# Padded and paced loads, whole-row scratch, and bilinear maps made four images at a time

**Profiler page.** The page is one execution under the profiler, slowest core; times in us unless marked ns, Lnnn a source line. Parts: engine busy times, 40 slices in busy tenths (PEclk is TensorE's granted clock), DMA queues, the critical chain, the costliest instruction groups (busy, mean ns, idle before and its releaser), DMA issues.

```text
span 1053.7 us, 17173 instructions
## 1 busy us (share of the span) xinstructions
PE 826.9 (78%) x6260; PEld 601.6 (57%) x6261; DVE 669.8 (64%) x1453; ACT 407.9 (39%) x710; POOL 207.1 (20%) x239
## 2 busy tenths in 40 slices
PE   0266999999999999818899445698989966159997
PEld 0143665666666665606767324576677746159997
DVE  1268999999888889326888687356566554313332
ACT  0054554567555565003444356234344332012321
POOL 1011132211123212011010254311121101421111
PEclk9999999999999999957999756558786675569999
DMA  5100000010000000140400000012221220221120
GB/s 147 47 24 16 16 16 16 16 31 17 16 17 16 16 1 16 38 172 29 184 29 29 27 28 28 14 30 34 32 37 29 34 30 1 60 75 53 45 56 9
DMA packets 54365, 40.43 MB, mean 38 GB/s; under 512 B 47035, under 2 KB 50697, under 8 KB 53910
## 3 DMA queue, kind: packets, MB, share of 16 engines
q1 hardware_dynamic: 52099, 35.63, 13.0%
q0 software_dynamic: 1984, 3.85, 1.2%
q10 hardware_dynamic: 228, 0.22, 0.1%
HBM read 31.56 MB, written 12.56 MB: 42 GB/s over the span
## 4 chain that ended last, share of the span: by engine, by line
PE 59%; DVE 16%; DMA 10%; issue 6%; SPq 5%; POOL 2%; ACT 2%; DVEq 0%; POOLq 0%; ACTq 0%
PE psum L566 15%; PE psum L577 6%; PE psum L895 6%; PE psum L646 4%; PE psum L906 4%; DMA rel_scratch<-se 4%; SPq L363 4%; DMA wstem<-in_stem_rows 4%; PE psum L542 3%; PE psum L531 3%; PE psum L795 2%; PE psum L807 2%; PE psum L652 2%; POOL slots_in L508 1%; PE psum L551 1%
## 5 line engine op out<-in xcount | busy, mean ns | idle before, releaser
L566 PE MATMUL psum<-wmapT,hpix 126*96 126x400 f32 x512 | 193.1, 518 | 7.9 <-issue 4.9
L1237 DVE TENSOR_TENSOR wmapT<-wmapT,tentx 126x800 f32<-126x800 f32 (+1 forms) x128 | 147.6, 1153 | 6.5 <-DVE wmapT L1228 0.5
L566 PEld LDWEIGHTS psum<-wmapT,hpix 126*96 126x96 f32 x512 | 78.6, 165 | 81.2 <-issue 73.8
L957 ACT ACTIVATE wmapT<-pall,pixneg 126x800 f32<-126x800 f32 (+1 forms) x128 | 116.7, 952 | 0.0
L415 POOL PARTITION_BROADCAST pall<-wdcn x16 | 46.4, 2898 | 326.4 <-issue 251.3
L577 PE MATMUL psum<-wdcn,samp 96*104 96x192 f32 (+1 forms) x512 | 87.2, 329 | 3.4 <-DVE samp L1241 3.4
L577 PEld LDWEIGHTS psum<-wdcn,samp 96*104 96x104 f32 (+1 forms) x512 | 82.2, 170 | 6.6 <-DVE samp L1241 5.4
L531 PE MATMUL psum<-wstem,xcol 49*126 49x96 f32 x512 | 41.3, 308 | 54.4 <-DVE wstem L1194 45.2
L1228 DVE TENSOR_SCALAR wmapT<-wmapT 126x800 f32<-126x800 f32 (+1 forms) x128 | 81.9, 640 | 0.9 <-ACT wmapT L957 0.9
L531 PEld LDWEIGHTS psum<-wstem,xcol 49*126 49x126 f32 x512 | 35.6, 212 | 66.3 <-DVE wstem L1194 44.8
L927 ACT ACTIVATE leak<-psum 126x384 f32<-126x384 f32 x64 | 27.9, 488 | 116.2 <-PE psum L531 116.2
(11 more groups left out here) (219 smaller groups left out, 1505.5 us busy)
## 6 DMA issues: line engine op xcount, KB each, us to landing
xcol<-in_xcol SPq DMA_DIRECT2D x32, 189.0 KB, 3.3
w<-in_e_w SPq DMA_DIRECT2D x1, 4656.0 KB
w<-in_e_w SPq DMA_DIRECT2D x1, 4608.0 KB
rel_scratch<-se SPq DMA_DIRECT2D x16, 248.6 KB
slots_in<-in_empty SPq DMA_DIRECT2D x1, 3860.0 KB
xg<-slots_in SPq DMA_DIRECT2D x20, 193.0 KB, 2.4
rel<-rel_scratch SPq DMA_DIRECT2D x64, 31.7 KB
wdcn<-in_dcn_w SPq DMA_DIRECT2D x1, 1152.0 KB
```

The lines of the kernel that those rows point to most:

```text
L566: m = mm(samp_ps[b % 2][:C1, 0:TAPS * POS], hpix[t % 3][:, b, k, :], wmapT[t % 2][:, k, b, :, :], start=(k == 0), stop=(k == NK - 1))
L957: nc.scalar.activation(wmapT[t % 2][:n, k, b, :, :], pall[t % 2][:n, 0, b, :, :], ACT.Abs, bias=pixneg[:n, 1 + k:2 + k]).then_inc(absy_rea ...
L1237: v.tensor_tensor(w, w, tentx[:n, b, :, :], ALU.mult).then_inc(map_ready, 1)
```

**Starting point.**

| what | before |
| --- | --- |
| median of three runs | 1056.28 us |
| profiled execution: its time, its span | 1055.67 us, 1053.7 us |
| TensorE matmul busy in the span | 826.9 us (78%) |
| VectorE, ScalarE, GpSimd busy | 669.8, 407.9, 207.1 us |
| 250 to 290 us: TensorE, VectorE, ScalarE busy, granted clock | 40.00, 35.38, 26.74 of 40 us, 1.00 |
| 800 to 840 us: the same | 36.20, 25.77, 15.28 of 40 us, 0.71 |
| quantiser weights, two loads of 576 KB: median from issue to landing | 8.1 us |
| slot reads, 20 of 193 KB: the same | 2.4 us |

**Task.**

```python
def tokenizer(x):                     # x: 64 images, 3 x 84 x 84
    h = leaky_relu(batchnorm(conv2d(x, stem_w, stem_b, 4)))      # 96 x 21 x 21
    offset = conv2d(h, off_w, off_b, 4)                          # 16 taps x (y, x) per position
    h = deform_conv(h, offset, dcn_w, dcn_b)                     # bilinear samples at shifted taps
    return leaky_relu(batchnorm(h, ...)).reshape(B, C, 16).transpose(0, 2, 1)

h = concatenate([cls_tok, tokenizer(x)], 1)      # 64 x 17 tokens x 192
h = h + attn0(layernorm(h))                      # 12 heads, normed queries and keys
h = h + quantized_ffn(layernorm(h))
h = h + attn1(layernorm(h))                      # scores + q . rel_emb[clip(s - t, -16, 16) + 16]
h = h + moe(layernorm(h))                        # 8 experts, the best one per token
```

**Change tried.** Four things change in one diff. Loads of 113 and 97 rows are padded to 128 or split into 96 and 1, the parameters are loaded during the tokenizer's fifth tile and the experts' weights expert by expert during the first attention. Each step of a map is one operation of 1,600 columns for all four images in place of two of 800, and the stem's second half and the order on ScalarE and VectorE move. The fold of the second batch norm and the centring of the first query weights run earlier. The scratch takes and gives whole rows of 600 scores in place of 33 of every 50.

```diff
-        wstem = sb("wstem", [64 + 49, C1], scope=tk)
-        bn1 = sb("bn1", [64 + 49, 4, C1], scope=tk)
+        wstem = sb("wstem", [128, C1], scope=tk)
+        bn1 = sb("bn1", [128, 4, C1], scope=tk)
...
-        bn2 = sb("bn2", [C1 + 1, 5, D], scope=tk)
+        bn2 = sb("bn2", [128, 5, D], scope=tk)
...
+            def load_weights():
+                for dst, name in weights:
+                    src = bcast(name, dst)
+                    if dst.shape[0] == KC + 1:
+                        sp.dma_start(dst[0:KC], src[0:KC]).then_inc(S["wt_in"], 16)
+                        sp.dma_start(dst[KC:KC + 1], src[KC:KC + 1]).then_inc(S["wt_in"], 16)
+                    else:
+                        sp.dma_start(dst[:], src).then_inc(S["wt_in"], 16)
...
                 spread_positions(t)
-            for dst, name in weights:
-                sp.dma_start(dst[:], bcast(name, dst)).then_inc(S["wt_in"], 16)
-
-            sp.dma_start(xs.rearrange("(j p) d -> j p d", p=128),
-                         bass.AP(io["empty"].tensor, 0, [[0, NS], [ROW, 128], [1, ROW]])).then_inc(S["rows_in"], 16)
+                if t == 4:
+                    load_weights()
+                if t == 8:
+                    sp.dma_start(xs.rearrange("(j p) d -> j p d", p=128),
+                                 bass.AP(io["empty"].tensor, 0, [[0, NS], [ROW, 128], [1, ROW]])).then_inc(S["rows_in"], 16)
...
-            for dst, name in ((w1, "e_w1"), (w2, "e_w2"), (eb2, "e_b2")):
-                sp.dma_start(dst[:], io[name]).then_inc(S["moe_in"], 16)
+            sp.dma_start(eb2[:], io["e_b2"]).then_inc(S["moe_in"], 16)
+            sp.dma_start(w1[KC:KC + 1], io["e_w1"][KC:KC + 1]).then_inc(S["moe_in"], 16)
+            for e in range(E):
+                sp.wait_ge(S["hattn_ready"], 2 * e + 1)
+                sp.dma_start(w1[0:KC, e, :, :], io["e_w1"][0:KC, e, :, :]).then_inc(S["moe_in"], 16)
+                sp.dma_start(w2[:, e, :, :], io["e_w2"][:, e, :, :]).then_inc(S["moe_in"], 16)
...
-                    sp.dma_start(view(scr[bass.ds(t, 1), :], [[H * NREL, TT], [NREL, H], [1, NREL]], whole=True),
-                                 view(se[u][:], [[TOK + NREL, H], [1, NREL]], TOK)).then_inc(qr_out[u], 16)
+                    sp.dma_start(view(scr[bass.ds(t, 1), :], [[RW, TT], [1, RW]], whole=True),
+                                 view(se[u][:], [[1, RW]])).then_inc(qr_out[u], 16)
...
-                                     view(scr[bass.ds(t, 1), :], [[H * NREL - 1, TOK], [NREL, H], [1, TOK]],
-                                          i * TOK * H * NREL + TOK - 1, whole=True)).then_inc(rel_in[u], 16)
+                                     view(scr[bass.ds(t, 1), :], [[RW - 1, TOK], [TOK + NREL, H], [1, TOK]],
+                                          i * TOK * RW + 2 * TOK - 1, whole=True)).then_inc(rel_in[u], 16)
...
             def sample(t, b, k0, k1):
                 if k0 == 0:
-                    pe.wait_ge(map_ready, MAPS * t + NK * (b // HALF) + NK)
+                    pe.wait_ge(map_ready, NK * t + NK)
...
                     sample(t, 0, 0, NK)
                 if new:
+                    stem(f, 1)
...
                     turn_stem(f, 0)
...
                 if old:
                     dcn(t)
-                if f + 1 < NT:
-                    stem(f + 1, 1)
...
-            def distance_y(t, q, k):
+            def distance_y(t, k):
...
-                nc.scalar.activation(wmapT[t % 2][:n, k, b, :, :], pall[t % 2][:n, 0, b, :, :], ACT.Abs,
+                nc.scalar.activation(wmapT[t % 2][:n, k, :, :, :], pall[t % 2][:n, 0, :, :, :], ACT.Abs,
...
-            def weights_out(t, q, k):
+            def weights_out(t, k):
...
-                w = wmapT[t % 2][:n, k, b, :, :]
-                v.tensor_tensor(w, w, tentx[:n, b, :, :], ALU.mult).then_inc(map_ready, 1)
+                w = wmapT[t % 2][:n, k, :, :, :]
+                v.tensor_tensor(w, w, tentx[:n, :, :, :], ALU.mult).then_inc(map_ready, 1)
```

More of the change, by code:

```diff
@@ L104, in build @@
         clsmat = sb("clsmat", [TT, D], scope=tk)
-        wstem = sb("wstem", [64 + 49, C1], scope=tk)
-        bn1 = sb("bn1", [64 + 49, 4, C1], scope=tk)
-        inv1 = sb("inv1", [64 + 49, C1], scope=tk)
-        shift1 = sb("shift1", [64 + 49, C1], scope=tk)
+        wstem = sb("wstem", [128, C1], scope=tk)
+        bn1 = sb("bn1", [128, 4, C1], scope=tk)
+        inv1 = sb("inv1", [128, C1], scope=tk)
+        shift1 = sb("shift1", [128, C1], scope=tk)
         woff = sb("woff", [C1, TAPS, 2 * TAPS], scope=tk)
         wdcn = sb("wdcn", [C1 + 1, TAPS, D], scope=tk)
-        bn2 = sb("bn2", [C1 + 1, 5, D], scope=tk)
+        bn2 = sb("bn2", [128, 5, D], scope=tk)
         inv2 = sb("inv2", [C1 + 1, D], scope=tk)
@@ L271, in build @@
         y_out = [sem(f"y_out{q}") for q in range(4)]
-        MAPS = 2 * NK
-        HALF = IPT // 2
         stem_ps = [bank[2], bank[3]]
@@ L289, in build @@
                    (tidx, "tidx"), (wr, "router"), (tokid, "tokid")]
-        NW = len(weights)
+        NW = len(weights) + sum(dst.shape[0] == KC + 1 for dst, _ in weights)
+        NMOE = 2 * E + 2
         quant = [(raw1, "f_w1"), (raw2, "f_w2"), (alw1, "f_aw1"), (alw1c, "f_aw1c"), (alw2, "f_aw2"),
@@ L294, in build @@
         NL = len(late) + 2
-        NQ = IPT * (TOK * H * NREL)
+        RW = H * (TOK + NREL)
+        NQ = TT * RW
         scr = nc.dram_tensor("rel_scratch", [NT, NQ], F32).ap()
@@ L412, in broadcast_positions @@
                 if t >= 2:
-                    pool.wait_ge(absy_ready, MAPS * (t - 1))
+                    pool.wait_ge(absy_ready, NK * (t - 1))
                 for n, xy in enumerate((1, 0)):
@@ L585, in front_and_back @@
                 if new:
+                    stem(f, 1)
+                    if f == 0:
+                        pe.wait_ge(par_in, 16 * NPAR)
                     turn_stem(f, 0)
@@ L603, in front_and_back @@
                 if f + 1 < NT:
+                    if f == 0:
+                        pe.wait_ge(ones_ready, 4)
                     stem(f + 1, 0)
                 if old:
+                    if t == 0:
+                        pe.wait_ge(par_ready, 3)
                     dcn(t)
-                if f + 1 < NT:
-                    stem(f + 1, 1)
             pe.wait_ge(par_ready, 1)
-            pe.wait_ge(ones_ready, 4)
+            pe.wait_ge(ones_ready, 2)
             stem(0, 0)
-            stem(0, 1)
-            pe.wait_ge(par_in, 16 * NPAR)
             front_and_back(-2)
@@ L617, in _ @@
             pe.wait_ge(pool_const, 6)
-            pe.wait_ge(par_ready, 3)
             for t in range(NT):
@@ L877, in _ @@
             m.then_inc(S["rk_ready"], 1)
-            pe.wait_ge(S["moe_in"], 48)
+            pe.wait_ge(S["moe_in"], 16 * NMOE)
             pe.wait_ge(S["owner_ready"], 1)
@@ L939, in offsets_out, with distance_x @@
                                      view(off_ps, [[G2, IPT], [IPT * G2, G2], [1, G2]]), ACT.Copy).then_inc(off_evac, 1)
-            def distance_x(t, q):
-                if q == 0:
-                    act.wait_ge(pall_ready, 2 * t + 1)
+            def distance_x(t):
+                act.wait_ge(pall_ready, 2 * t + 1)
                 if t > 0:
-                    act.wait_ge(map_ready, MAPS * (t - 1) + NK * q + NK)
-                b = slice(HALF * q, HALF * q + HALF)
-                nc.scalar.activation(tentx[:, b, :, :], pall[t % 2][:PK, 1, b, :, :], ACT.Abs,
+                    act.wait_ge(map_ready, NK * t)
+                nc.scalar.activation(tentx[:], pall[t % 2][:PK, 1, :, :, :], ACT.Abs,
                                      bias=pixneg[:, 0:1]).then_inc(absx_ready, 1)
-            def distance_y(t, q, k):
-                if q == 0 and k == 0:
+            def distance_y(t, k):
+                if k == 0:
                     act.wait_ge(pall_ready, 2 * t + 2)
@@ L977, in front_and_map @@
                     dcn_out(t - 1)
+                if mapped:
+                    distance_x(m)
+                    distance_y(m, 0)
                 if new:
@@ L981, in front_and_map @@
                 if mapped:
-                    distance_x(m, 0)
-                    for k in range(3):
-                        distance_y(m, 0, k)
+                    distance_y(m, 1)
                 if new:
@@ L988, in front_and_map @@
                 if mapped:
-                    distance_y(m, 0, 3)
-                    distance_x(m, 1)
-                    distance_y(m, 1, 0)
+                    distance_y(m, 2)
                 if new:
@@ L995, in front_and_map @@
                 if mapped:
-                    distance_y(m, 1, 1)
+                    distance_y(m, 3)
                 if new:
                     offsets_out(f)
-                if mapped:
-                    distance_y(m, 1, 2)
-                    distance_y(m, 1, 3)
                 if f + 1 < NT:
@@ L1176, in root @@
                 return n
-            for u in range(2):
-                for r in range(2):
```

(79 more changed lines are left out.)

**Outcome.** Run time went down by 6.4%.

The kernel after took 986.42 us (median of four runs, 983.74 to 993.74) against 1055.99 us for the kernel before. The ratio is 0.9362, with a 95% interval from 0.9303 to 0.9421. The profiled execution took 986.08 us, with a span of 984.2 us.

What follows compares the result with a forecast made beforehand. It took one transfer to bound the first stretch and TensorE the tiles; the second attention waited for scores behind a write. Sum: 1056 - 38 + 10 - 8 - 22 = 998 us, range 970 to 1026.

Steps and rivals of the forecast that it cites:

- the stem's arrival: First stretch: padded to 128 rows, the stem's weights should arrive near 10 us instead of about 40 us into the run.
- the second fold: First stretch: the fold of the second batch norm was to wait for loads until about 22 us.
- the first sampling at 53 us: End of the first stretch: first sampling matmul near 53 us instead of 91.4 us, 38 us less, all on the path.
- bound by one transfer: First stretch: the stem's weights, 42.4 KB in 113 rows landing about 40 us into the run, were taken as its bound.
- a loop from the whole map over the first sampling and the stem's second half to the next map: Tiles: image 0 needs the whole map, the stem's second half follows its sampling; 0.7 us more per tile, 10 in all.
- VectorE's idle start: Tiles: VectorE was to idle some 3 us at each tile's start, as the stem's second half runs after image 0's sampling.
- the stretched step: Tiles: VectorE's last product, seemingly stretched by GpSimd's broadcast (1,751 ns in the 63-row form), was to come onto the path.
- The merged steps: Tiles: map steps at 1,600 columns, estimated 1.8 and 1.0 us, take 1.3 us off VectorE's 19.4 per tile, off the path.
- a wait of 7.0 us for the last parameter load and the centring: Between the stages: the wait goes as weights come eleven tiles earlier; with the centring about 8 us less.
- half of a wait of 42.6 us: Second attention: half of VectorE's wait for relative scores counted, 22 us, as TensorE is busy some 36 of 40 us.
- The write itself: Second attention: the scratch write, 7.04 us before, was put near 2.6 us as whole rows.

**Why the prediction was right, and where it was not.**

The forecast was 998 us in a range of 970 to 1026; measured were 986.4 us. The main cause of the measured 69.6 us is two waits for DMA that went: the slow loads ahead of the first sampling (38.3 us) and the scratch write in the second attention (35.9 us, of which the write alone gave 31.1 us).

**The first stretch: right in size, with two links wrong.** The forecast put the stem's arrival near 10 us, the second fold near 22 us and the first sampling at 53 us; they came at 6.2, 18.1 to 23.9 and 53.1 us. The fold was to wait for its loads until 22 us; it waited for none and started at 18.1 us, straight behind VectorE's step of the stem, so that 53 us came out to the microsecond is in part luck. The forecast also called the stretch bound by one transfer, the stem's weights, which was too narrow. With the stem's two loads alone padded on the old kernel, the first sampling went from 91.4 to 63.3 us. With only the second batch norm put back to 97 rows on the new one, it went from 53.1 to 64.8 us. So about 28 us are the stem's, and the other 10 us need the second load's padding; whether they need the earlier fold too was not run. The 113-row load of 42.4 KB landed 39.11 us after its start, together with its batch norm; padded to 128 rows and so larger, it took 5.03 us. The Trainium skill, page "DMA: Bandwidth & Descriptors", section "Why a DMA increments its semaphore by 16 and not by 1", says that a transfer is spread over the largest number of DMA engines up to 16 that divides the outermost dimension of both its sides, which is one for 113 or 97 rows and 16 for 128. The times here fit that, 39.11 against 5.03 us; the rows shown do not count the engines.

**The tiles: right in size, with two links wrong.** The forecast was 0.7 us more per tile and 10 us in all, by a loop from the whole map over the first sampling and the stem's second half to the next map. Measured were 23.15 against 22.5 us a tile and 8.5 us for the stretch. Here is that loop in the kernel after, from its timeline:

```profile
240.87 2.93 PE L579 MATMUL psum<-wmapT,hpix 126*96 126x400 f32 x8 [0.44 <-DVE wmapT L1241]
...
243.73 1.12 PE L544 MATMUL psum<-wstem,xcol 49*126 49x96 f32 x16
...
245.40 1.02 DVE L1258 TENSOR_TENSOR hpix<-psum,leak 126x384 f32<-126x384 f32 x2 [3.82 <-ACT leak L942]
...
257.08 1.12 PE L544 MATMUL psum<-wstem,xcol 49*126 49x96 f32 x16
...
258.76 1.02 DVE L1258 TENSOR_TENSOR hpix<-psum,leak 126x384 f32<-126x384 f32 x2 [0.68 <-ACT leak L942]
...
259.41 1.86 POOL L428 PARTITION_BROADCAST pall<-hch  x1
259.69 2.42 DVE L1233 TENSOR_SCALAR wmapT<-wmapT 63x1600 f32<-63x1600 f32 x1
...
262.15 1.82 DVE L1241 TENSOR_TENSOR wmapT<-wmapT,tentx 63x1600 f32<-63x1600 f32 x1
...
264.02 2.93 PE L579 MATMUL psum<-wmapT,hpix 126*96 126x400 f32 x8 [0.43 <-DVE wmapT L1241]
```

The finished map releases the sampling at 240.87 us. TensorE runs the stem's second half behind it and comes to the first half of the next tile's stem 16.21 us after the sampling's start (257.08). VectorE waits for that half, through ScalarE, then takes the last clip and the last product, and the map is finished 6.89 us later, at 263.97 us (262.15 + 1.82). The next sampling follows at 264.02 us.

With the stem's second half put back behind the tile before, and all else of the new maps kept, the same two parts took 15.03 and 6.88 us, the map was finished 0.60 us before TensorE came to the sampling, and a tile took 22.51 us. So the 1.18 us of the moved stem use up that slack and leave 0.64 us more per tile. The kernel then took 973.5 us.

The first link that failed is VectorE's idle start. It was forecast at 3 us and is 3.82 us, but VectorE waits once more, for the next stem (0.68 us), before the map's last steps, so the late start does not lengthen the tile. The second is the stretched step: it is the last clip (2.42 us), not the product. The whole map and the stretched clip are links of the loop, as forecast, but cost nothing alone (22.51 us with both). Without the stretch, about 1.4 us, the loop would by these numbers be shorter than TensorE's 22.51 us; that is an estimate, and no run took the stretch away.

The merged steps are off the path, as the forecast said: with the stem behind the tile before, halves and whole steps both took 22.51 us a tile, although whole steps left VectorE busy for 123.0 in place of 132.6 of 150 us. With halves, ScalarE's old order and the stem in its new place a tile took 24.34 us, by waits for ScalarE, so that kernel does not tell what whole steps save in the loop above.

**Between the stages: near in size, partly by luck.** The forecast was 8 us, from a wait of 7.0 us for the last parameter load and the centring; it was 5.7 us. The wait of 7.0 us ended at 449.7 us, but TensorE's last matmuls of the tokenizer ended only at 448.3 us, so at most 1.4 us of the wait stood on the path. From these matmuls to VectorE's next step on the tokens went 3.5 us before and 0.4 us after, so the wait and the centring together gave 3.1 us. The other 2.6 us were not forecast: GpSimd's idle time ahead of the first layer norm fell from 10.8 to 8.2 us. It was 10.8 to 11.2 us in the three kernels that keep the late weight loads and the centring in this stretch, and 8.0 to 8.9 us in the five that move them; no run shows which of the two matters, or how. The step that failed is that a wait's whole length was counted without asking what else ended then.

**The second attention: right mechanism, mis-sized.** The forecast took half of a wait of 42.6 us, put at 22 us, since TensorE was busy 36 of 40 us and so seemed a bound; the stage lost 35.9 us. With the whole-row scratch alone on the old kernel, it lost 31.1 us. The write itself was put at 2.6 us and took 3.2, and the waits for the scores fell from 42.6 to 10.6 us, which is 32.0 us. The busy share was no bound, because it was busy time at a low clock. The kernel before shows how the wait did this (timeline, start us, us, and the idle time before with what ended it):

```profile
717.98 0.70 PE L781 MATMUL psum<-ident,qkx 104*128 104x104 f32 x6
...
727.02 0.48 DVE L1494 TENSOR_TENSOR sc<-se,rel 104x312 f32<-104x312 f32 x1 [5.27 <-DMA rel<-rel_scratch]
...
729.32 1.61 PE L825 MATMUL psum<-wproj,oT 96*104 96x192 f32 x4 [2.95 <-ACT oT L1018]
...
730.72 1.25 PE L781 MATMUL psum<-ident,qkx 104*128 104x104 f32 x6
```

VectorE waits 5.27 us for the scores, TensorE stands idle for 2.95 us, and the next tile's six transposes take 1.25 us in place of 0.70. In that tile the matmuls are slow and the wait for the scores is short (1.41 us): the same cost in another form. From 720 to 760 us the mean granted clock was 0.78 before, a mix of 2.4 and 1.2 GHz. In the kernel after it is 1.00 where the stage runs evenly:

```profile
684.00:724.00 40.00, 33.73 (x364) 26.11 (x362) 31.89 (x90) 20.97 (x45) 8.86 (x12) 1.00 0.29 56
724.00:764.00 40.00, 35.45 (x399) 27.55 (x400) 31.27 (x87) 20.60 (x45) 10.42 (x15) 1.00 0.27 55
```

Over the whole stage TensorE's busy time fell from 178.0 to 147.9 us (sums over the stage's windows) with the same matmuls to do. Shortening the write alone on the old kernel brought the granted clock of 720 to 760 us from 0.78 to 1.00. How much of the 35.9 us is the wait itself and how much the clock can't be told apart here, since the one edit changes both.

**The sum.** -38.3, +8.5, -5.7, +2.0 (first attention and feed-forward, where kernels that left it alone also differed by up to 3 us), -35.9 and -0.1 make the 69.5 us of the spans; the forecast had -38, +10, -8 and -22. The second attention gave 13.9 us more than forecast, and the smaller misses of the other stretches brought the error down to 12 us.

**What to carry to other kernels.**

Look for loads whose time doesn't fit their bytes: padding 113 and 97 rows to 128, with an earlier fold, took 38.3 us off the start here, though it moves more bytes. Before counting TensorE's busy share as a bound, look at the granted clock in the same stretch; here, at 0.71 to 0.78, TensorE looked busy for up to 36 of 40 us, and the stage still lost 35.9 us when 32.0 us of waits went. When work is moved to where an engine looks free, follow the loop once around, over every engine in it: half a stem placed behind the first sampling cost 10.8 us in the tiles (365.4 against 354.6 us), although TensorE's waits for the map in the trace are 0.4 us each.

**What the runs showed of the hardware that was not expected.**

A larger write was faster: 375.4 KB in whole rows took 3.2 us, and 248.6 KB in runs of 33 scores took 7.0 us.

GpSimd's broadcast of the positions stretches a clip of VectorE on 63 rows of 1,600 columns from 0.97 us, in the kernel after's last map with no broadcast beside it, to 2.42 us. The Trainium skill, page "SBUF — State Buffer", section "Who interferes with whom", says that VectorE in a mode that uses both its port pairs shares one of them with GpSimd, that the engine which issues first holds it for the whole instruction, and that the other is blocked. The traces fit that: the broadcast started at 259.41 us and ended at 261.27, the clip started at 259.69 and ended at 262.11. The kernel whose stem was put back shows that the stretch costs nothing where VectorE has slack: 22.51 us a tile with it.
